# The first head pair of two attention layers placed by one-hot products, and the last layer reordered

**Profiler page.** The page is one execution under the profiler, slowest core; times in us unless marked ns, Lnnn a source line. Parts: engine busy times, 40 slices in busy tenths (PEclk is TensorE's granted clock), DMA queues, the critical chain, the costliest instruction groups (busy, mean ns, idle before and its releaser), DMA issues. The chain is left out here.

```text
span 930.4 us, 13439 instructions; the slowest of 8 cores (921.6 to 930.4 us)
## 1 busy us (share of the span) xinstructions
PE 844.7 (91%) x4415; PEld 625.8 (67%) x4415; DVE 632.7 (68%) x1401; ACT 439.2 (47%) x949; POOL 437.2 (47%) x436
## 2 busy tenths in 40 slices
PE   4889999988989999999999999999897969988985
PEld 3655555666757778777787877877675756555564
DVE  4577978575768685866948668496568455667666
ACT  3344545544265453654546454463544314435534
POOL 1245646755677454574546736464403313325331
PEclk9899999998989999999999998999898788999997
DMA  6634343305442333324333432334010664652010
GB/s 160 190 94 128 101 136 92 103 23 145 94 104 70 89 78 93 79 80 89 82 80 80 98 87 65 84 76 104 13 44 0 188 227 147 188 162 79 1 36 12
DMA packets 45991, 88.44 MB, mean 95 GB/s; under 512 B 7009, under 2 KB 7777, under 8 KB 45826
## 3 DMA queue, kind: packets, MB, share of 16 engines
q1 hardware_dynamic: 40578, 74.56, 30.1%
q10 hardware_dynamic: 5344, 13.01, 5.1%
HBM read 77.66 MB, written 12.91 MB: 97 GB/s over the span
## 5 line engine op out<-in xcount | busy, mean ns | idle before, releaser
L2121 POOL TENSOR_TENSOR mix_pieces_low<-ring,mix_pieces_high 128x512 fp32r<-128x512 f32 x109 | 140.0, 1305 | 112.0 <-ACT mix_pieces_high L2117 112.0
L2117 ACT ACTIVATE mix_pieces_high<-ring 128x512 fp32r<-128x512 f32 x109 | 64.4, 619 | 46.6 <-PE banks L112 20.1
L110 PE MATMUL banks<-xnT_high,mix_pieces_high 128*128 128x512 f32 x192 | 85.1, 443 | 0.0
L112 PE MATMUL banks<-xnT_high,mix_pieces_low 128*128 128x512 f32 x192 | 77.8, 405 | 0.0
L111 PE MATMUL banks<-xnT_low,mix_pieces_high 128*128 128x512 f32 x192 | 77.7, 405 | 0.0
L2619 POOL TENSOR_TENSOR mix_qT<-ret_rope_a,ret_rope_b 128x512 f32<-128x512 f32 x32 | 42.0, 1312 | 62.0 <-DVE ret_rope_b L2718 62.0
L2697 DVE SCALAR_TENSOR_TENSOR ret_dec<-ret_rows,mix_lw,ret_limit 128x128 f32<-128x128 f32 x128 | 69.6, 602 | 0.1
L869 ACT ACTIVATE l_probs<-banks 128x1024 f32<-128x1024 f32 (+1 forms) x48 | 41.9, 877 | 55.6 <-PE banks L733 55.6
L1756 DVE TENSOR_REDUCE l_mcol<-banks 128x2 fp32r<-128x1024 f32 (+1 forms) x64 | 49.7, 810 | 26.0 <-PE banks L1463 25.9
L2553 ACT ACTIVATE mix_side_wh<-banks,ret_gw 128x512 fp32r<-128x512 f32 x31 | 21.2, 683 | 94.1 <-PE banks L2409 94.1
L628 POOL TENSOR_TENSOR mixed<-mixed,l_acted 128x512 f32<-128x512 f32 x28 | 36.8, 1316 | 60.3 <-ACT l_acted L853 60.3
(11 more groups left out here) (370 smaller groups left out, 2281.6 us busy)
## 6 DMA issues: line engine op xcount, KB each, us to landing
l_qp<-l_q SPq DMA_DIRECT2D x32, 256.0 KB, 4.7
ring<-in_l_wo SPq DMA_DIRECT2D x32, 256.0 KB, 3.4
ret_rows<-decay_rows SPq DMA_DIRECT2D x32, 256.0 KB, 5.1
ring<-in_l_gw SPq DMA_DIRECT2D x32, 256.0 KB, 2.8
ring<-in_l_q SPq DMA_DIRECT2D x29, 256.0 KB, 3.6
mix_we_raw<-in_l_we ACTq DMA_DIRECT2D x14, 512.0 KB, 5.0
l_q<-l_qh SPq DMA_DIRECT2D x16, 256.0 KB
l_kp<-l_k SPq DMA_DIRECT2D x16, 256.0 KB, 4.0
```

The source lines that it names most:

```text
L110: pe.matmul(out, lh, rh, start=(start and c == 0), stop=False)
L112: last = pe.matmul(out, ll, rh, start=False, stop=(stop and c == n - 1))
L2117: act.activation(self.wh[:, slot, :], self.raw(i), ACT.Copy).then_inc(self.w_high, 1)
L2121: pool.tensor_tensor(self.wl[:, slot, :], self.raw(i), f32(self.wh[:, slot, :]), ALU.subtract).then_inc(self.w_low, 1)
```

**Timings so far.**

| what | value |
|---|---|
| time, median of 3 runs (range) | 936.64 us (931.62 to 938.88) |
| profiled execution: its time, its span | 932.13 us, 930.4 us |
| TensorE busy | 844.7 us (91%) |
| VectorE, ScalarE, GpSimd busy | 632.7, 439.2, 437.2 us |
| mean granted TensorE clock, core 0 | 0.929 of full |
| span of the cores | 921.6 to 930.4 us |

**Computes.**

```python
xn = layernorm(x)                         # layer 0: 32 heads of 16, one key and value head, causal
s = attn0(xn); g = silu(experts0(xn)); x = x + s * g
xn = layernorm(x); x = x + retention1(xn) * silu(ffn1(xn))
xn = layernorm(x)                         # layer 2: 32 heads of 16, own keys and values, biases, causal
s = attn2(xn); g = silu(dense_and_lora(xn)); x = x + s * g
xn = layernorm(x)                         # layer 3: 8 heads of 8, no mask
qk = (xn @ Wqk.T + b).reshape(b, n, 8, 8, 2); q, k = qk[..., 0], qk[..., 1]
v  = xn @ Wv.T + b
s  = (softmax(q @ k.T) / 8) @ v @ Wo.T + bo
g  = silu(scale * ([xn_exc, -4 * xn_inh] @ kernel))       # kernel holds zeros and ones
x  = x + s * g
```

**Modification.** In layers 0 and 2 the first pair of heads no longer takes the way through DRAM: one-hot matrices, built by VectorE from the identity, place the high and low parts into the pair layout with two products for queries (layer 0) and four for queries and keys (layer 2); ScalarE or VectorE copies the result. The three row rounds of that pair move up between the expert tiles (layer 0) or value products (layer 2). For the last layer the constants are loaded in layer 2, after its tenth pair, into tiles that live on. Its own rows are picked from x and normed with a picked mean and deviation, then transposed. Casting the gate's kernel moves from VectorE to ScalarE, one half of the masked queries to GpSimd, the table load for exponentials ahead of the norm; scores come right after the gate, and the output product is one plain fp32 product in place of three split ones.

```diff
+        self.k8 = core.ring[:, 3, :].bitcast(mybir.dt.uint8).rearrange("p (c n) -> p c n", c=KC)
+        self.wo, self.bo = core.ring[:, 0, :], core.ring[:, 1, :]
+        self.ei, self.bias = stage.sb("ei", [P, KC]), stage.sb("bias", [P, 2])
+        self.head_of_row, self.sc = stage.sb("head_of_row", [P, 8]), stage.sb("sc", [P, 1])
+        self.consts_in, self.out_in = stage.sem("last_consts_in"), stage.sem("last_out_in")
+
+    def load_ahead(self, sp):
+
+        ins = self.ins
+        sp.dma_start(self.k8, ins["l3_k"]).then_inc(self.consts_in, 16)
+        sp.dma_start(self.ei[:, :], ins["ei"]).then_inc(self.consts_in, 16)
+        sp.dma_start(self.bias[:, :], ins["l3_bias"]).then_inc(self.consts_in, 16)
+        sp.dma_start(self.head_of_row[:, :], ins["head_of_row"]).then_inc(self.consts_in, 16)
+        sp.dma_start(self.sc[:, :], ins["l3_scale"].partition_broadcast(P)).then_inc(self.consts_in, 16)
+        sp.dma_start(self.wo, ins["l3_wo"]).then_inc(self.out_in, 16)
+        sp.dma_start(self.bo, ins["l3_bo"].partition_broadcast(P)).then_inc(self.out_in, 16)
...
+def place_columns(core, dve, out, slots, E):
+
+    return dve.tensor_copy(out.rearrange("p (h s r) -> p h s r", h=2, r=E)[:, :, slots, :],
+                           core.ident[:, 0:2 * E].rearrange("p (h r) -> p h r", h=2).unsqueeze(2).broadcast_to(
+                               [P, 2, len(range(*slots.indices(4))), E]))
...
+        place = oh[:, KC - 1, 0:2 * P].rearrange("p (i n) -> p i n", i=2)
+        pair_turned, pair_kept = st.sem("pair_turned"), st.sem("pair_kept")
+        PAIR_BANK = 2
...
-            for m in range(PG):
+            for m in range(1, PG):
                 load_pair(m)
...
-            for i in range(AHEAD):
-                if bank_of(i) == FREE_BANK:
-                    pe.wait_ge(q_low, 1)
-                tile(i, 0, KC)
+            def place_queries():
+
+                pe.wait_ge(prepared, 4)
+                pe.wait_ge(q_high, 1)
+                pe.matmul(ps[:, PAIR_BANK, :], place[:, 0, :], qh[:, :], start=True, stop=False)
+                pe.wait_ge(q_low, 1)
+                pe.matmul(ps[:, PAIR_BANK, :], place[:, 1, :], ql[:, :], start=False, stop=True).then_inc(pair_turned, 1)
+
+            tile(0, 0, KC)
+            place_queries()
+            tile(1, 0, KC)
             pe.wait_ge(k_ready, 1)
+            rows(0, 0)
+            tile(2, 0, KC)
+            pe.wait_ge(biased_done, 2)
+            rows(0, 1)
+            tile(3, 0, KC)
+            pe.wait_ge(biased_done, 3)
+            pe.wait_ge(v_kept, 1)
+            rows(0, 2)
             for n in range(-LEAD, NP):
                 for r in range(3):
                     if n >= 0:
                         cols(n, r)
-                    if n + LEAD < NP:
-                        if n == -LEAD and r:
-                            pe.wait_ge(biased_done, r + 1)
-                        if n == -LEAD and r == 2:
-                            pe.wait_ge(v_kept, 1)
+                    if -LEAD < n < NP - LEAD:
                         rows(n + LEAD, r)
...
+            act.wait_ge(pair_turned, 1)
+            act.activation(qp[:, 0, :], ps[:, PAIR_BANK, :], ACT.Copy).then_inc(pair_kept, 1)
...
+            place_columns(core, dve, place[:, 0, :], slice(0, 3, 2), E).then_inc(prepared, 1)
+            place_columns(core, dve, place[:, 1, :], slice(1, 2), E).then_inc(prepared, 1)
...
             add_bias(0)
             low_chunk(dve, chunk_low_v, 4)
             add_bias(1)
+            maxima(0, 0)
             low_chunk(dve, chunk_low_v, 6)
+            maxima(0, 1)
             add_bias(2)
             add_bias(3)
+            maxima(0, 2)
+            keep_maxima(0)
...
-            def turn_own(t):
-
+            def choose_norm():
+
+                pe.wait_ge(norm_of.scaled, NT)
+                for t in range(NT):
+                    last = pe.matmul(ps[:, PV_BANK, 0:2], sel[:, t, :], core.mv[:, t, :], start=(t == 0), stop=(t == NT - 1))
+                last.then_inc(norm_chosen, 1)
+
+            def turn_own():
+
+                pe.wait_ge(xo_ready, 1)
                 for c in range(KC):
-                    last = pe.matmul(ps[:, XO_BANK, c * P:(c + 1) * P], norm_of.xn[:, t, c * P:(c + 1) * P], sel[:, t, :],
-                                     start=(t == c == 0), stop=(t == NT - 1 and c == KC - 1), skip_group_check=True)
-                if t == NT - 1:
-                    last.then_inc(xo_turned, 1)
+                    last = pe.transpose(ps[:, XO_BANK, c * P:(c + 1) * P], norm_of.xn[:, 0, c * P:(c + 1) * P],
+                                        core.ident[:, :])
+                last.then_inc(xo_turned, 1)
 
             def choose_own(t):
                 pe.wait_ge(x_done, t + 1)
@@ -1540,24 +1616,36 @@
                 if t == NT - 1:
                     last.then_inc(x_chosen, 1)
 
+            def place_pair():
+
+                pe.wait_ge(places_made, 4)
+                pe.wait_ge(q_low, 1)
+                pe.matmul(ps[:, PAIR_Q_BANK, :], place[:, 0, :], qh[:, :], start=True, stop=False)
+                pe.matmul(ps[:, PAIR_Q_BANK, :], place[:, 1, :], ql[:, :], start=False, stop=True).then_inc(pair_turned, 1)
+                pe.wait_ge(k_low, 1)
+                pe.matmul(ps[:, PAIR_K_BANK, :], place[:, 2, :], kh[:, :], start=True, stop=False)
+                pe.matmul(ps[:, PAIR_K_BANK, :], place[:, 3, :], kl[:, :], start=False, stop=True).then_inc(pair_turned, 1)
+
             turned_product(0, 0)
             turned_product(0, 1)
-            for t in range(3):
-                value_product(t)
-            pe.wait_ge(q_low, 1)
+            value_product(0)
+            place_pair()
+            value_product(1)
+            pe.wait_ge(mask_made, 1)
+            rows(0, 0)
+            value_product(2)
+            pe.wait_ge(v_kept, 2)
+            rows(0, 1)
             value_product(3)
-            pe.wait_ge(k_low, 1)
+            pe.wait_ge(v_kept, 3)
+            rows(0, 2)
             adapter_product()
-            pe.wait_ge(v_kept, 1)
             last_use = ("v", 3)
-            pe.wait_ge(mask_made, 1)
             for n in range(-LEAD, NP):
                 for r in range(3):
                     if n >= 0:
                         cols(n, r)
-                    if n + LEAD < NP:
-                        if n == -LEAD and r:
-                            pe.wait_ge(v_kept, r + 1)
+                    if -LEAD < n < NP - LEAD:
                         rows(n + LEAD, r)
...
-            for t in range(NT - 1):
-                norm_of.turn(pe, t)
-                turn_own(t)
+            norm_of.turn(pe, 0)
             choose_own(2)
-            norm_of.turn(pe, NT - 1)
-            turn_own(NT - 1)
+            norm_of.turn(pe, 1)
             choose_own(3)
+            choose_norm()
+            norm_of.turn(pe, 2)
+            norm_of.turn(pe, 3)
+            turn_own()
...
+            keep_values(0)
+            dve.wait_ge(pair_turned, 2)
+            dve.wait_ge(minus_in, 16)
+            dve.tensor_scalar(kp[:, 0, :], ps[:, PAIR_K_BANK, :], minus[:, 0:1], None, ALU.add).then_inc(pair_kept, 1)
+            keep_values(1)
+            maxima(0, 0)
+            keep_values(2)
+            maxima(0, 1)
+            keep_values(3)
+            maxima(0, 2)
+            keep_maxima(0)
...
+            dve.wait_ge(norm_chosen, 1)
+            dve.tensor_copy(own_norm[:, :], ps[:, PV_BANK, 0:2]).then_inc(norm_kept, 1)
+            dve.wait_ge(norm_kept, 1)
+            dve.wait_ge(x_chosen, 1)
+            dve.wait_ge(norm_of.turned, 1)
+            dve.tensor_scalar(norm_of.xn[:, 0, :], ps[:, own_bank, :], own_norm[:, 0:1], own_norm[:, 1:2], ALU.subtract,
+                              ALU.mult).then_inc(xo_ready, 1)
...
-            sp.dma_start(bias[:, :], ins["l3_bias"]).then_inc(consts_in, 16)
-            sp.dma_start(head_of_row[:, :], ins["head_of_row"]).then_inc(consts_in, 16)
-            sp.dma_start(k8[:, :, :], ins["l3_k"]).then_inc(gate_in, 16)
-            sp.dma_start(ei[:, :], ins["ei"]).then_inc(gate_in, 16)
-            sp.dma_start(sc[:, :], ins["l3_scale"].partition_broadcast(P)).then_inc(gate_in, 16)
-            sp.dma_start(wo[:, :], ins["l3_wo"]).then_inc(wo_in, 16)
-            sp.dma_start(bo[:, :], ins["l3_bo"].partition_broadcast(P)).then_inc(wo_in, 16)
...
-            pe.wait_ge(wg_made, 2)
             for c in range(KC):
-                pe.matmul(ps[:, GATE_BANK, :], xoh[:, c, :], wg[:, c, :], start=(c == 0), stop=False)
-                last = pe.matmul(ps[:, GATE_BANK, :], xol[:, c, :], wg[:, c, :], start=False, stop=(c == KC - 1))
-            last.then_inc(gate_done, 1)
...
+                gate(c)
+            pe.wait_ge(k_high, 1)
+            pe.wait_ge(k_doubled, 1)
+            pe.wait_ge(cleared, 2)
+            for i in range(4):
+                score(i)
...
+            pe.wait_ge(x_kept, 1)
+            score(ORDER.index(own_bank))
```

(148 more changed lines are left out.)

135 lines of the change are left out of this document (68 added, 67 removed).

**After the run.** The edit saved 1.9% of the run time.

The changed kernel took 917.94 us, the kernel before 936.13 us in the same comparison (medians of ten runs each). The ratio is 0.9807, with a 95% interval from 0.9745 to 0.987: 18 us faster, between 12 and 24. Whether that is more or less than 2% stays open, as the interval holds both.

A forecast was written before the change was run, and what follows sets the result against it. TensorE was busy 91% of the span, so only idle time before it could go: 4.5 us (layer 0), 6 (layer 2) and 6 (last layer), 16.5 in sum, less 2 for clock, giving 922 us, 80% between 915 and 931.

The forecast's parts named there:

- Layer 0, forecast 4.5 us: First pair in layer 0: waits for DRAM and maxima go, two products are added, slow products end; 4.5 us gained.
- the first pair's wait for its way through DRAM: Layer 0: the 3.1 us that the first pair's rows wait should go, as rows run between the expert tiles.
- a 1.4 us wait for the maxima's DMA: Layer 0: the first columns' 1.4 us wait for the maxima should go, as these start some 8 us sooner.
- the lower clock behind the wait: Layer 0: products right after the wait took 0.63 us instead of 0.39, about 1 us lost.
- Layer 2, forecast 6 us: First pair in layer 2: waits of 4.1 and 2.8 us, about 1 us of slow products, four products added; 6 us gained.
- the maxima's 2.8 us wait: Layer 2: the second of the two first-pair waits, 2.8 us, counted among what the change can take.
- Last norm and layer, forecast 6 us: Last layer: less picking, no cast-gate wait, earlier scores and table load, no split before the output product; 6 us gained.
- The way to the query product: Last norm: three of four picking groups (1.06 us each) fall away, but the new pick waits; perhaps 1 us left.
- The table load: Last layer: a table load of 1.28 us leaves ScalarE's path.
- The chain of exponentials: Last layer's softmax: a ScalarE chain of eight exponentials (0.69 us) and four copies (0.60 us) that only starts earlier.
- The output product: Last layer: of the 2.1 us wait the split, some 0.7 us, goes; one fp32 product may cost as much as three fp32r.
- The 2 us given back to a lower clock: Whole kernel: a denser TensorE was granted only 0.81 of its clock between 735 and 745 us; 2 us given back.

**Why the prediction was right, and where it was not.**

The forecast was 922 us, 14.6 us less than the 936.64 us measured then; measured were 917.94 us and a ratio of 0.9807, 18 us (12 to 24) less. It named three places, the first pair of heads in layer 0, the same in layer 2, and the last layer with its norm, and in all three the time fell. **The main cause is the last layer with the norm ahead of it**: 42.1 us before and 34.0 us after on the median core, 8.1 us; with that part alone the same stretch took 33.8 us where two kernels without it took 41.6. Behind it come layer 2 with 4.4 us (168.0 to 163.6) and layer 0 with 3.5 us (53.7 to 50.2, on the slowest core 5.8). That is 16 us of medians. On the slowest core 18.2 us are split into 4.8 of layer 0, 2.4 of layer 2, 7.7 of the last norm and layer, and 3.3 of the retention layer, which is not changed.

Free of that layer's clock the change is worth about 13 us, an estimate from cores that ran with hardly any or no time at a granted clock of 0.81. With one part each on one chip they were 3.3, 3.3 and 6.7 us shorter than such cores of the kernel before (13.3 in sum); on another chip the changed kernel without its early table load was 12.4 us shorter than such cores of the kernel before. That is less than the 16 us of stage medians, into which scatter and the half clock enter. So the forecast is met, and a few of the 18 us come from the clock.

- **Layer 0, forecast 4.5 us, measured 3.5 on the median core and 4.9 with this part alone.** Right: the first pair's wait for its way through DRAM, 3.1 us on core 0, is gone, and so are the slow products behind it. Wrong: a 1.4 us wait for the maxima's DMA was said to stand before the first columns and to go. It stood before the columns of the second pair, and is 1.4 us before and after. Under-sized: about 1 us was put for the lower clock behind the wait. TensorE at half clock (granted 0.50, its lower level, 1.2 of 2.4 GHz) after the wait of core 0, with a product at half clock and one at full:

```profile
42.60:46.00 3.40, 3.40 (x11) 2.69 (x12) 2.56 (x11) 0.00 (x0) 0.00 (x0) 0.50 1.00 318
```

```profile
44.35 0.63 PE L111 MATMUL banks<-mix_we_low,xnT_high 128*128 128x512 f32 x1
...
46.51 0.39 PE L111 MATMUL banks<-mix_we_low,xnT_high 128*128 128x512 f32 x1
```

  On the chip where the parts ran alone, the sixteen cores of the two kernels without the layer 0 part kept the wait (2.5 to 5.0 us). The three that had no half clock before the first columns reached these after 50.6 to 51.7 us, the five with 3.4 us of it after 52.2 to 54.2, the eight with 6.8 us after 54.6 to 56.2; without the wait it is 49.0 to 51.0 us, and no core has half clock there. The length of the wait does not explain that: two cores with 3.3 and 3.4 us of it, the first without half clock and the second with 6.8 us, took 51.7 and 54.7 us. So of the 4.9 us only 1 to 2 remain where the clock stayed full, and the rest hangs on the clock. That the forecast came out near all the same is partly luck: a wait that stayed was counted, and the clock's share was too small.
- **Layer 2, forecast 6 us, measured 4.4.** To the first columns the gain was 5.6 us (7 with this part alone), more than the 4.1 us wait, and again the clock is in it: the eight cores spent 8.9 to 15.2 us of that stretch at half clock before and 6.0 to 8.0 after. The step that failed is that the maxima's 2.8 us wait would go too: 1.8 us for VectorE took its place, and another 1.8 us for the maxima's DMA at the next pair. TensorE now arrives sooner at a loop in which maxima (VectorE), their DMA and the exponentials (ScalarE) follow one another, and the rest of the layer takes 2.7 us longer (103.7 to 106.4; with this part alone 108.0 against 105.0 and 105.5). Sorted by their time at half clock, the cores of all eight profiles give 1.3 us of such a loss to the change itself, an estimate, and leave the rest to more half clock and to scatter.
- **Last norm and layer, forecast 6 us, measured 8.1.** The terms were under-sized. The way to the query product was to give 1 us and gave 2.4: with the 16 picking products put back it was 1.3 us longer, and the rest, by difference, comes with the order of the other engines. Of these 1.3 us only 0.7 were left at the end, as the lighter norm cost clock right behind it. The way from the query product to the first exponential gave 3.7. Loading the constants in layer 2 carries most of it: with the loads put back at the start of the block it grew by 3.0 us, as ScalarE waited 4.8 us for them with queries and keys behind. The table load was worth 1.2 us in its place (ScalarE was indeed the path there) and 0.6 us in the end. The Trainium skill, page "ScalarE: Activation LUTs", section "What ACT_TABLE_LOAD costs", gives about 1283 ns for the load itself; the trace before agrees with 1.28 us.
- **The chain of exponentials** was said only to start sooner, but it became shorter itself, 7.5 to 5.4 us. ScalarE on core 0, first before, then after:

```profile
910.70 1.48 ACT L3020 ACTIVATE own_probs<-banks,own_minus_top 128x512 f32<-128x512 f32 x2
913.44 0.60 ACT L3016 ACTIVATE own_probs_turned<-banks 128x512 f32<-128x512 f32 x1 [1.27 <-PE banks L2986]
913.93 1.26 ACT L3020 ACTIVATE own_probs<-banks,own_minus_top 128x512 f32<-128x512 f32 x2
```

```profile
894.89 1.89 ACT L3129 ACTIVATE own_probs<-banks,own_minus_top 128x512 f32<-128x512 f32 x3
897.06 0.69 ACT L3129 ACTIVATE own_probs<-banks,own_minus_top 128x512 f32<-128x512 f32 x1 [0.28 <-DVE own_minus_top L3187]
897.64 0.59 ACT L3133 ACTIVATE own_probs_turned<-banks 128x512 f32<-128x512 f32 x1
```

  Before, a copy of a transposed head came after every second exponential, three of the four copies inside the chain, and the first one held ScalarE for 1.27 us because its transposition stood behind all scores on TensorE. After, four exponentials come first and only two copies are inside. One copy of 0.60 us and 1.6 us of waits for transpositions less, with 0.3 us of wait for a maximum more, make up nearly all of the 2.1 us. The maxima also come faster, negated in one instruction and with VectorE's copies behind them; no run parts the two.
- **The output product.** It was said that one fp32 product may cost as much as three fp32r ones. At an equal clock it costs somewhat more, as these rows show: the kernel before on core 0 (half clock) and on core 2 (full clock), the changed kernel on core 0 (full), and the kernel with the old picking products on core 0 (half):

```profile
922.93 0.31 DVE L3092 STREAM_TRANSPOSE own_o<-own_weighed 128x128 f32<-128x128 f32 x1
...
923.96 0.79 PE L110 MATMUL banks<-own_woh,own_oh 128*128 128x512 f32 x1 [2.15 <-DVE own_ol L3094]
...
925.64 0.69 DVE L3096 TENSOR_TENSOR own_mix<-banks,own_silu 128x512 f32<-128x512 f32 x1 [1.74 <-PE banks L112]
```

```profile
921.19 0.50 PE L110 MATMUL banks<-own_woh,own_oh 128*128 128x512 f32 x1 [2.15 <-DVE own_ol L3094]
921.53 0.40 PE L111 MATMUL banks<-own_wol,own_oh 128*128 128x512 f32 x1
921.77 0.40 PE L112 MATMUL banks<-own_woh,own_ol 128*128 128x512 f32 x1
```

```profile
905.84 0.31 DVE L3219 STREAM_TRANSPOSE own_o<-own_weighed 128x128 f32<-128x128 f32 x1
...
906.30 1.10 PE L3105 MATMUL banks<-ring,own_o 128*128 128x512 f32 x2 [1.56 <-DVE own_o L3219]
907.43 0.69 DVE L3221 TENSOR_TENSOR own_mix<-banks,own_silu 128x512 f32<-128x512 f32 x1 [1.28 <-PE banks L3105]
```

```profile
886.16 2.04 PE L3090 MATMUL banks<-ring,own_o 128*128 128x512 f32 x2 [1.57 <-DVE own_o L3204]
```

  The three passes took 0.97 us at full clock (cores 2 and 3) and 1.65 at half clock (the six others); the fp32 product takes 1.10 and 2.04. On core 0 it is 2.7 us from the last transposition to the multiplication before and 1.6 after, 1.1 us less; at full clock before and after it is 2.0 and 1.6, so the splits that fell away give 0.4 us and the clock the other 0.7. And the last exponential to the end fell by only 0.2 us: at full clock the stretch from the last exponential to the multiplication was 6.6 us before and is 7.1 after, at half clock 7.3 before and 8.1 in the kernel with the picking products put back. So the new order costs 0.5 to 0.8 us behind the last exponential, and the gain of 0.2 us is the clock's. The trace puts the weighing of the first four heads (1.08 us on TensorE) ahead of the last head's transpositions, where these would otherwise start; that this is the cost is read from the trace, no run tried it.
- **The 2 us given back to a lower clock.** Not seen in the total. What the clock did in the retention layer was larger and not tied to the change. But three kernels with one part each, measured later on one chip, all had 483 to 484 us there, whichever part it was, and so, as an estimate, had the kernel before on that chip: in one of its runs all eight cores took 906.7 to 911.4 us, which leaves about 483 us for that layer. So a piece of the 18 us, 3.3 us on the slowest core, comes from that level and not from the change, as far as these runs show. The Trainium skill, page "TensorE: Matmul & The Clock Gate", section "Seeing it yourself", tells of a peak-current limiter that takes a whole die to 13/16 of the clock when three of its cores run dense matmuls. The level agrees (0.81). The whole die does not: with the layer 0 part alone cores 6 and 7 ran 155 and 162 us at it, and 4 and 5 on the same die not at all. The measurement decides here.

Whether fewer pauses make that level rarer in the first comparison (all eight cores 118 us or more at it before; two cores 149 us, two 27, two 15, two none after) is open: there is one profile of each there.

**What to carry to other kernels.**

Where a first tile goes through DRAM only to change its layout, two or four one-hot products of 0.23 us each take the place of a wait of 3 to 4 us. Count the slow clock behind such a wait as part of its price (in layer 0 it was the larger part), and look at which engine's loop TensorE then meets, because part of the gain stops there. At a block's start, ask which small constant stands in front of an in-order engine: one late scale held ScalarE for 4.8 us and moved the end by 3. Compare two forms of a product at the same granted clock: across clocks, one fp32 product looked cheaper than three fp32r ones, and at an equal clock it is dearer. When untouched stages move by more than the change, compare stage by stage and by granted clock, not by the whole time.

**What the runs showed of the hardware that was not expected.**

- The 0.81 level came to pairs of neighbouring cores. In the later kernels, on two chips, it was one stretch: cores 6 and 7, or 2 and 3, or none, for 154 to 163 us in all (parted for 3 to 7 us on one core of four of the pairs), with the other cores at none. It began at 223 to 225 us in the three kernels with one part each and at 57 us in the two with the constants or the picking products put back, where it made layer 0 some 15 us longer (175 to 178 instead of some 162 us). The slower core of the pair ended 6 to 15 us after the slowest of the other six and set the time; the kernel with the table load put back, where no pair had it, was the fastest of all at 900.86 us. In the first comparison it came in pieces of 3 to 15 us, 25 of them on core 0 before, the same on both cores of a pair or nearly so.
- Taking TensorE work out of the norm cost clock right behind it: with 16 more products in the norm the next stage took 4.2 us on all eight cores, without them 4.2 to 7.3 us, at a granted clock of 0.76 on core 0 between 885 and 892 us. A second kernel without them, on the chip of the one with them, also had 4.2 to 7.3 us.
- One fp32 product of 128x512 took 1.10 us at full clock and 2.04 us at half, in two instructions, against 0.97 and 1.65 us for three fp32r passes in a row. A single fp32r product has a spacing of 0.23 us, so the fp32 product is nearly five of these.
